# W_base split late, and an order of its own for the first three tiles of the stream, in a two-phase attention and LoRA kernel

### What is the reference?

```python
k = 154                                      # per (batch, position), over 256 channels
mask = top_k_mask(ctx, k)
f1, f2 = mask * ln(x), (1 - mask) * ln(x)
A1, A2 = gates(conv1d(max_and_mean(f1))), gates(conv1d(max_and_mean(f2)))
x = x + f1 * A1 + f2 * A2
x = x + 2 * sum_h softmax(ln(x) @ Wr.T + br)[h] * 8 * ln(x) @ A[h].T @ B[h].T      # 8 heads, rank 16
x = x + softmax(ln(x) @ ctx.T) @ ctx
x = x + ln(x) @ W_base.T + b_base + 2 * sum_e top2(ln(x))[e] * ln(x) @ A1[e].T @ B1[e].T
```

### Which lines change?

The eight blocks of W_base leave steps 0 and 1 of the selection. They are loaded from step 7 on, into the key buffer and an x buffer that the last batch leaves free; ScalarE now makes two passes over each (scale, then round) in place of one, and GpSimd makes the low part that VectorE made. Three of ScalarE's parts lie between the last two counting passes, four ahead of the sums of batch 7, one behind them. The ctx of batch 0 is loaded and rounded in the first phase, into buffers that both phases now share. In the stream the gates of tiles 0 to 5 are turned in two other banks (pair_ps), gate has two buffers, the table of Exp is loaded early, and steps 0 to 2 have an order of their own on each engine (ramp). The later steps are as before, but for the second gate buffer and ctx buffer.

```diff
+        x_in, c_in = ([[sb(f"{n}_in{j}{h}", [P, D]) for h in range(CH)] for j in range(2)] for n in ("x", "c"))
+        v_c_in = x_in[1]
+        v_hi = [halves(c_in[0][0]), halves(x_in[0][0])]
+        v_lo = [halves(c_in[0][1]), halves(x_in[0][1])]
+        k_hi, k_lo = (c_in[1][h][:, :].bitcast(F16).rearrange("p (u c) -> p u c", u=DC) for h in range(CH))
+        q_c_loaded = sems("q_c_loaded")
+        v_hi_ready, v_lo_ready, k_turned = sem("v_hi_ready"), sem("v_lo_ready"), sem("k_turned")
...
+        b_in = [keys[(B - 3) % 3][:, 4 * s:4 * s + 4, :].rearrange("p u c -> p (u c)") for s in range(2)]
+        b_hi_rows, b_lo_rows = ([halves(x_in[B % 2][h])[:, s, :] for s in range(2)] for h in range(2))
...
-            load_base(0)
             for n in range(4):
                 load_weights(n)
-            load_base(1)
             load_x(0)
-            load_x(1)
-            for o in range(DC):
-                turn_base(o)
-                if o + 2 < DC:
-                    load_base(o + 2)
-                if o == 2:
-                    load_keys(2)
             sp.dma_start(bn[:, 0:1], env["bn_gamma"].partition_broadcast(P)).then_inc(small_in, 16)
             sp.dma_start(bn[:, 1:2], env["bn_beta"].partition_broadcast(P)).then_inc(small_in, 16)
+            load_x(1)
+            load_keys(2)
...
+            sp.wait_ge(masked, B - 2)
+            sp.wait_ge(proven, B - 2)
+            load_base(0)
+            load_base(1)
+            for o in range(DC):
+                turn_base_hi(o)
+                turn_base_lo(o)
+                if o + 2 < DC:
+                    load_base(o + 2)
+                if o == 3:
+                    sp.wait_ge(x_normed, CH * B)
+                    for h in range(CH):
+                        sp.dma_start(v_c_in[h][:, :], ctx_in[0, h * P:(h + 1) * P, :]).then_inc(q_c_loaded[h], 16)
...
@@ -326,17 +347,21 @@
                 act.wait_ge(b_loaded[o % 2], 16 * (o // 2) + 16)
                 if o >= 2:
                     act.wait_ge(b_hi_turned[o % 2], 16 * (o // 2))
-                    act.wait_ge(b_lo, o - 1)
-                act.activation(b_hi_rows[o % 2][:, :], b_in[o % 2], ACT.Copy, scale=WS).then_inc(b_hi, 1)
+                else:
+                    act.wait_ge(x_normed, CH * (B - 1))
+                act.activation(b_in[o % 2], b_in[o % 2], ACT.Copy, scale=WS).then_inc(b_scaled, 1)
+                act.wait_ge(b_scaled, o + 1)
+                act.activation(b_hi_rows[o % 2], b_in[o % 2], ACT.Copy).then_inc(b_hi, 1)
             def step(b):
                 passes = ((b, 0), (b - 1, 2), (b, 1), (b - 1, 3))
-                for place, (c, i) in enumerate(passes):
+                for c, i in passes:
                     if real(c):
                         act.wait_ge(keys_copied, 4 * c + 4)
                         count_pass(c, i)
-                    for o in BASE_IN.get((b, place), ()):
-                        base_hi_part(o)
+                    if (b, i) == (B, 2):
+                        for o in range(3):
+                            base_hi_part(o)
...
             for b in range(B + 1):
                 step(b)
+            for o in range(3, 7):
+                base_hi_part(o)
             hi_of_up(4)
...
+            base_hi_part(7)
+            act.wait_ge(c_turned, 4 * B)
+            for h in range(CH):
+                act.wait_ge(q_c_loaded[h], 16)
+                act.activation(v_hi[0][:, h, :], v_c_in[h][:, :], ACT.Copy).then_inc(v_hi_ready, 1)
...
+            def base_lo_part(o):
+                pool.wait_ge(b_hi, o + 1)
+                if o >= 2:
+                    pool.wait_ge(b_lo_turned[o % 2], 16 * (o // 2))
+                pool.tensor_tensor(b_lo_rows[o % 2], b_in[o % 2], b_hi_rows[o % 2], ALU.subtract).then_inc(b_lo, 1)
             pool.wait_ge(scale_ms, 1)
             pool.tensor_tensor(sd[:, :], ms[:, :], half_power[:, :], ALU.pow).then_inc(scale_root, 1)
             for b in range(1, B + 2):
                 if real(b - 1):
                     scale_and_shift(b - 1)
+                    if b == B:
+                        base_lo_part(0)
+                        base_lo_part(1)
                     normalise(b - 1)
+                    if b == B:
+                        base_lo_part(2)
                 if real(b - 2) and b - 2 < B - 1:
                     gather(b - 2)
+            for o in range(3, DC):
+                base_lo_part(o)
...
+def gate_area(t, first, later):
+    return first if t < 2 * RAMP else later
...
+        pair_ps = ps("pair_ps", [P, D], scope)
         q_small = ps("q_small", [P, HALF], scope)
-        bank = [ps(f"bank{i}", [P, HALF], scope) for i in range(3)]
+        bank = [pair_ps[:, HALF:D]] + [ps(f"bank{i}", [P, HALF], scope) for i in range(1, 3)]
+        f_small = pair_ps[:, 0:HALF]
...
-        gate = sb("gate", [P, DC, P], F32, scope)
+        gate = [sb(f"gate{j}", [P, DC, P], F32, scope) for j in range(2)]
+        warm = sb("r_warm", [P, 1], F32, scope)
...
-            for t in range(2):
+            for t in range(4):
                 load_x(t)
-            load_ctx(0)
-            for t in range(2, 4):
-                load_x(t)
+            turn_keys(0)
...
+            value_lo(0)
+            value_lo(1)
             nl.pool_rstd(pool, 0)
             nl.pool_rstd(pool, 1)
-            value_lo(0)
-            steps(step)
...
             def turn_gate(t, *free):
                 since(pe, (gate_ready, t + 1), *free)
+                area = gate_area(t, pair_ps, turned_ps)
                 for c in range(DC):
-                    last = pe.transpose(turned_ps[:, c * P:(c + 1) * P], gate[:, c, :], ident[:, :])
+                    last = pe.transpose(area[:, c * P:(c + 1) * P], gate[t % 2][:, c, :], ident[:, :])
                 last.then_inc(gate_turned, 1)
...
+            def ramp(n):
+                m = n - 1
+                left, right = slice(0, HALF), slice(HALF, D)
+                project(nl, 0, 0, l_small, (l_lo, n), l_projected, n)
+                turn_gate(n + 3, (x_added, n + 3))
+                pe.wait_ge(l_scaled, n + 1)
+                pe.transpose(l_small[:, 256:256 + P], l_low[:, :], ident[:, :]).then_inc(l_turned, 1)
+                since(pe, (l_lo, n + 1), (q_added, 2 * (n - 2) + 1))
+                rise(0, L0, left, l_low_hi, l_low_lo, True).then_inc(l_full, 1)
+                since(pe, (q_added, 2 * (n - 2) + 2))
+                rise(0, L1, right, l_low_hi, l_low_lo, True).then_inc(l_full, 1)
+                if m >= 0:
+                    scores(m)
+                    turn_exp(m)
+                    values(m, n, True)
...
-                since(act, (gate_turned, t))
+                since(act, (gate_turned, t - 1))
                 for c in range(DC):
                     n = batch * DC + c
-                    last = act.activation(gate[:, c, :], mask[:, batch, c, half * P:(half + 1) * P], ACT.Identity,
+                    last = act.activation(gate[t % 2][:, c, :], mask[:, batch, c, half * P:(half + 1) * P], ACT.Identity,
                                           bias=coef[:, 1, n:n + 1], scale=dcoef[:, n:n + 1])
...
+            def ramp(n):
+                m = n - 1
+                exp_l(n)
+                if n == 0:
+                    nl.scalar_norm(act, 1, (nl.lo_ready, 1))
+                elif n == 1:
+                    nl.scalar_norm(act, 2, (nq.lo_ready, 1))
+                else:
+                    nf.scalar_norm(act, 0, (nq.lo_ready, 2))
+                    nl.scalar_norm(act, 3, (nf.lo_ready, 1))
+                low_hi_l(n)
+                gates(n + 4, (n + 4) // 2, n % 2)
+                if m >= 0:
+                    exp_q(m)
+                    exp_hi(m)
+                nq.scalar_norm(act, n, (nl.lo_ready, n + 2))
+                if n == 1:
+                    value_hi(2)
+                    value_hi(3)
                 m, k, fs = n - 1, n - 3, (s + 1) % 2
...
-            for t in range(4):
-                if t == 3:
-                    nl.scalar_norm(act, 0, (x_added, 2))
+            for t in range(3):
                 gates(t, t // 2, t % 2)
-            value_hi(0)
-            steps(step)
+            act.activation(warm[:, :], env["ones"][:, 0:1], ACT.Exp)
+            nl.scalar_norm(act, 0)
+            gates(3, 1, 1)
+            steps(ramp, step)
...
+            def ramp(n):
+                m = n - 1
+                gates(n, n - 3, True, False)
+                if n == 2:
+                    nf.vector_lo(dve, 0)
+                nl.vector_lo(dve, n + 1)
+                low_part(l_small[:, 256:256 + P], l_low_hi, l_low_lo, l_hi, l_lo, n)
+                for half, acc in ((0, L0), (1, L1)):
+                    add(n, half, acc, 1.0 / WS, l_full, l_added)
+                nq.vector_stats(dve, n, (l_added, 2 * n + 2))
+                if m >= 0:
+                    max_q(m)
+                multiply(n + 3)
+                if m >= 0:
+                    dve.wait_ge(q_exp, m + 1)
```

(143 more changed lines are left out.)

53 lines of the change are left out of this document (19 added, 34 removed).

### Where does the old version spend its time?

One profiled execution on the slowest core, in us unless ns is written; L12 is line 12 of the kernel. 1 busy time (PEld: TensorE's weight loads), 2 busy tenths in 40 slices (PEclk: granted clock), 3 DMA queues, 4 the chain that ended last, 5 costly groups with the idle time before them and its releaser, 6 DMA issues. The chain is left out here.

```text
span 722.5 us, 10383 instructions
## 1 busy us (share of the span) xinstructions
PE 509.3 (70%) x3202; PEld 349.0 (48%) x3202; DVE 516.4 (71%) x1564; ACT 403.2 (56%) x1017; POOL 192.5 (27%) x265
## 2 busy tenths in 40 slices
PE   5136175456345513324569999999999999999997
PEld 4026175456245513313345665556655665565543
DVE  3836598997899995636658777877778787666441
ACT  4389678888889313653556456554565544533210
POOL 1010243242153300122223234332343322422110
PEclk9999985555555555556779999999999999999999
DMA  8588816303100001348365775976859759483421
GB/s 313 127 212 181 227 52 146 119 1 119 59 0 2 1 1 65 109 88 203 75 145 131 174 162 132 199 153 170 156 141 191 160 133 160 118 158 49 88 59 58
DMA packets 182482, 87.36 MB, mean 121 GB/s; under 512 B 170752, under 2 KB 170752, under 8 KB 182416
## 3 DMA queue, kind: packets, MB, share of 16 engines
q1 hardware_dynamic: 182272, 86.09, 50.4%
q10 hardware_dynamic: 144, 0.52, 0.2%
HBM read 40.45 MB, written 8.39 MB: 68 GB/s over the span
## 5 line engine op out<-in xcount | busy, mean ns | idle before, releaser
L291 ACT ACTIVATE compared<-keys,lower 128x256 bf16<-128x256 f32 x256 | 126.0, 494 | 28.1 <-DVE lower L627 21.6
L831 PE MATMUL bank<-base_hi,nf_hi 128*128 128x512 f16 x256 | 97.1, 379 | 2.6 <-DVE resid L1218 2.6
L831 PE MATMUL bank<-base_hi,nf_lo 128*128 128x512 f16 x256 | 97.1, 379 | 0.0
L831 PE MATMUL bank<-base_lo,nf_hi 128*128 128x512 f16 x256 | 97.1, 379 | 0.0
L478 PE MATMUL sums_ps<-ones,xn 128*128 128x1 f32 x256 | 55.7, 352 | 27.1 <-DVEq L697 22.2
L478 PEld LDWEIGHTS sums_ps<-ones,xn 128*128 128x128 f32 x256 | 55.2, 332 | 27.7 <-issue 22.7
L1218 DVE SCALAR_TENSOR_TENSOR resid<-bank,resid 128x512 f32<-128x512 f32 x64 | 41.5, 681 | 26.8 <-PE bank L831 26.8
L1054 POOL TENSOR_TENSOR resid<-resid,bias_bc 128x1024 f32<-128x1024 f32 x16 | 37.7, 2359 | 69.1 <-ACT nf_hr L881 69.1
L1162 ACT ACTIVATE gate<-mask,coef,dcoef 128x128 f32<-128x128 uint8 x128 | 50.8, 481 | 8.3 <-PE turned_ps L1087 7.6
L1087 PE MATMUL turned_ps<-ident,gate 128*128 128x128 f32 x128 | 22.1, 330 | 38.0 <-DVE nl_lr L886 27.6
L291 ACT ACTIVATION_READ_ACCUMULATOR compared<-keys,lower 128x1 f32 x256 | 48.0, 187 | 0.0
(11 more groups left out here) (218 smaller groups left out, 1521.7 us busy)
## 6 DMA issues: line engine op xcount, KB each, us to landing
x_in<-in_x_dram SPq DMA_DIRECT2D x16, 512.0 KB, 5.1
resid<-in_x_dram SPq DMA_DIRECT2D x16, 512.0 KB, 4.1
q_c_in<-in_ctx_dram SPq DMA_DIRECT2D x16, 512.0 KB, 3.9
out_dram<-resid SPq DMA_DIRECT2D x16, 512.0 KB, 3.2
c_in<-in_ctx_dram SPq DMA_DIRECT2D x15, 512.0 KB, 5.6
shut<-in_L_ffn_W_base_dram SPq DMA_DIRECT2D x8, 512.0 KB, 4.2
c_in<-in_ctx_dram ACTq DMA_DIRECT2D x1, 512.0 KB, 4.8
cruc<-in_L_ffn_A_dram SPq DMA_DIRECT2D x1, 512.0 KB, 9.4
```

The lines of the kernel that those rows point to most:

```text
L291: last = act.activation(compared[b % 2][:, u, :], keys[b % 3][:, u, :], ACT.Sign, bias=lower[b % 3][:, u:u + 1], accum_out=signs[b % 3][:, ...
L831: last = pe.matmul(acc, w, m, start=(first and n == 0), stop=(final and n == len(pairs) - 1))
```

### How long did it take before?

| | us |
|---|---|
| median of 3 runs | 722.32 |
| profiled execution, time | 724.25 |
| profiled execution, span | 722.5 |
| busy PE / DVE / ACT / POOL in the span | 509.3 / 516.4 / 403.2 / 192.5 |
| PE busy in 380 to 500 us (120 us) | 119.4 |
| PE busy in 290 to 360 us (70 us) | 28.3 |

### What happened to the run time?

The kernel now needs 4.1% less time.

The changed kernel takes 692.02 us (median of 4 runs, 691.75 to 693.72) against 722.17 us before (also of 4 runs): a ratio of 0.959, 95% interval 0.9567 to 0.9614, or 30 us less. The profiled execution has a span of 691.9 us against 722.5.

The account below looks back on a forecast made before the run. The prediction took TensorE's matmuls to bound the kernel from 377 us on, so only their start could move. It summed 722.3 - 21 + 5 - 14 = 692 us, with a range of 680 to 708.

Parts of the forecast that it names:

- The dense steps are untouched, so only their start counts: From 377 us on, TensorE's matmuls bound the kernel; the change can only move the point where those steps begin.
- W_base out of the selection's first steps, 21 us: Selection start: 13 us for step 0, 3 for blocks in step 1, 5 between the searches of batches 0 and 1.
- the keys of batch 2: Between searches of batches 0 and 1: 5 of 8 us saved, as these keys no longer queue behind block transposes.
- Late blocks give back 5 us, because the last ones hold the sums or the barrier: Selection end: first blocks hidden in ScalarE's 16.55 us idle time, last ones delay the sums or barrier; 5 us lost.
- The chain of blocks: Load, two ScalarE passes, subtraction, two transposes, two buffers deep; at 10 us per block, barrier near 296 us.
- The ramp, 14 us: about 4 us in each of three steps and 2 at the start: First gate to dense layer: 14 us saved by removed turned_ps waits, ready keys of batch 0 and second gate buffer.

### Why was the prediction right, and where its steps were not?

The main cause of the 30 us is that engines which work in order no longer stand behind a load or a busy bank: ScalarE behind blocks of W_base at the start (alone, the move of W_base brought 1.85%, 13 us net), ScalarE and TensorE behind a ctx load and turned_ps in the ramp, the first steps of the stream (alone, the new ramp brought 1.98%, 14.5 us). 692 us were forecast and 692.0 measured, and that closeness is in part luck. The forecast was 21 us won at the start, 5 given back at the end of the selection and 14 won in the ramp; the traces have 24.6, 9.5 and 15.5, and these errors nearly cancel.

- **The dense steps are untouched, so only their start counts.** Right: from the first dense projection to the end both traces take 345.5 us.
- **W_base out of the selection's first steps, 21 us.** The term was a little small: the lead was 20.7 us at the end of the search of batch 0 and 24.6 at that of batch 6. For the search of batch 0 alone the forecast had 16 us, 13 for a wait and 3 for ScalarE's own work. Before the change ScalarE waited there for two blocks, 12.7 and 2.4 us, and made seven passes over W_base of about 1 us each. Between the searches of batches 0 and 1 another 5 us were forecast and 4.7 came; that the keys of batch 2 were the reason was not tested. VectorE's work on W_base was not the cost: the old kernel with its low parts 8 columns wide took 719.8 us against 721.5, a difference within the noise, with the wait still 11.4 us of 12.7. That the wait was is read from the trace by what is left; no run took it away alone.
- **Late blocks give back 5 us, because the last ones hold the sums or the barrier.** The step that failed. 9.5 us were given back, 7.7 of them in the step between the last two searches, ahead of any sum or barrier. The work had moved to GpSimd, and each of its 2.1 us subtractions of two SBUF tiles could hold a VectorE instruction: three of 8 columns went from 0.17 us to 1.9 to 2.1. With the subtraction 8 columns wide and the loads, ScalarE's passes and the transposes in place (W_base then has no low part) the step fell from 30.3 to 22.7 us and the kernel to 682.6 us. The Trainium skill, "SBUF — State Buffer", section "Who interferes with whom", says that a VectorE instruction with two SBUF inputs contends with a GpSimd instruction that reads SBUF; by that rule the trace agrees for these subtractions. The trace before showed a small case of it too: an 8-column VectorE instruction took 0.70 us in place of 0.16 and ended together with a GpSimd addition of two SBUF inputs (254.23 and 254.20).
- **The chain of blocks.** It did not hold the changed kernel, but stood close: with GpSimd at least 5.5 us per block in place of 2.1 the kernel took 701.5 us.
- **The ramp, 14 us: about 4 us in each of three steps and 2 at the start.** The sum was nearly right (15.5 us), its distribution wrong. Between the first logits of tile 0 and of tile 1 the time fell from 24.8 to 14.6 us, 10.2 us in one step; the next steps won 0.5 and 2.9, the start 1.7. The prediction named the turned_ps waits but not ScalarE's longest wait in the stretch, 8.8 us for a ctx load queued behind the transposes of tile 1. A second ctx buffer alone took that wait away and brought only 4 us, since TensorE's wait of 5.9 us for turned_ps lay behind it; other banks for the first gates brought another 6.5 us. The last 4 us, barely clear of noise, came with the order of the steps, the second gate buffer, the early table and ctx in the first phase, which were not run apart.
- **TensorE's clock.** The mean granted clock of the ramp was 0.63 before and 0.70 after, and TensorE was busy 43.4 us before and 40.0 after between first gate and first f_nmax, the first maximum of the dense layer. That is not what the large step won: with the new ramp and W_base early the stretch from tile 0 to tile 1 had a clock of 0.62 (0.57 before) and took 13.9 us.

### What carries over to other kernels?

Price work that is moved by the engine it lands on and by that engine's neighbour: here an idle GpSimd was not free for an operation with two SBUF inputs while VectorE ran a chain of short ones, and cost 9.4 us (692.0 against 682.6). In a pipeline's first steps look for in-order waits one behind another, since removing one shows the next: ScalarE's 8.8 us of waiting for a load were worth 4 us alone and 10.5 with TensorE's wait behind it. And set bounds for a buffer chain from its slowest engine per block: 3.4 us or more on top of 2.1 per block cost 9.5 us here.

### What did the runs show of the hardware?

GpSimd scaled a 128x1024 float32 tile into float16 with one operand in 2.77 us, longer than the subtraction of two tiles into float16 (2.12 us) and more than twice the normalisation of one tile into float32 (1.2 us). VectorE's two-input instructions were not held through the whole of that scaling: one of them took about 1.0 us when the scaling began, the following ones 0.17 us while it still ran (233.14, inside 231.76 + 2.77). The same section of the Trainium skill, "SBUF — State Buffer", "Who interferes with whom", says that whoever issues first gets the shared pair of ports for the whole instruction; the subtractions show such a hold and this scaling does not, and here the measurement decides.

The hold goes both ways. In the changed kernel a pair of GpSimd's subtractions that began at 212.66, while a VectorE instruction of 2048 columns with two inputs ran until 214.20, took 5.59 us; another such pair took 4.19. With the subtraction 8 columns wide, the one in that place still took 1.59 us and ended at 214.34, just behind that VectorE instruction (214.28), while others of its width took 0.20.
